# Attention row maxima from 32-row matmuls in four row quarters, reduced over four PSUM banks at once, with one projection bank and two stacks

**Profiler page.** The page is one execution under the profiler, slowest core; times in us unless marked ns, Lnnn a source line. Parts: engine busy times, 40 slices in busy tenths (PEclk is TensorE's granted clock), DMA queues, the critical chain, the costliest instruction groups (busy, mean ns, idle before and its releaser), DMA issues.

```text
span 982.5 us, 12043 instructions
## 1 busy us (share of the span) xinstructions
PE 955.0 (97%) x4400; PEld 702.0 (71%) x4400; DVE 649.2 (66%) x944; ACT 356.2 (36%) x573; POOL 317.3 (32%) x242
## 2 busy tenths in 40 slices
PE   7999999999999999999999999999999999999997
PEld 3675566666666665556777888888888888888886
DVE  5678877877787778783875576536754565457436
ACT  2435555555544555563322321222313113221120
POOL 4537766676667668975100000000000000000000
PEclk9999999999999999999999999999999999999999
DMA  6452423352335334321201201001101002010012
GB/s 235 107 130 66 108 66 86 86 150 66 86 77 150 75 87 120 128 75 43 108 1 43 68 19 44 1 0 43 44 1 43 1 12 75 0 43 11 33 43 86
DMA packets 27289, 65.41 MB, mean 67 GB/s; under 512 B 4768, under 2 KB 5024, under 8 KB 25440
## 3 DMA queue, kind: packets, MB, share of 16 engines
q1 hardware_dynamic: 26592, 64.25, 22.9%
q10 hardware_dynamic: 640, 0.39, 0.2%
HBM read 31.99 MB, written 7.34 MB: 40 GB/s over the span
## 4 chain that ended last, share of the span: by engine, by line
PE 86%; DVE 5%; POOL 5%; issue 2%; ACT 1%; DMA 1%; ACTq 0%; SPq 0%; POOLq 0%
PE bank L347 23%; PE bank L348 22%; PE bank L349 22%; PE bank L495 6%; PE bank L475 5%; PE bank L462 4%; POOL p_sum L743 4%; PE bank L451 1%; PE bank L508 1%; DVE neg_max L1007 1%; PE bank L445 1%; DVE x_in L987 1%; POOL rstd L697 1%; DMA x_in<-x_in 1%; DVE o_raw L1032 1%
## 5 line engine op out<-in xcount | busy, mean ns | idle before, releaser
L1007 DVE TENSOR_REDUCE neg_max<-bank 128x1 f32<-128x512 f32 x256 | 170.9, 674 | 78.7 <-PE bank L475 78.0
L857 ACT ACTIVATE probs<-bank 128x512 f32<-128x512 f32 x256 | 151.8, 597 | 173.5 <-PE bank L462 169.9
L743 POOL TENSOR_TENSOR p_sum<-p_sum,probs 128x512 f32<-128x512 f32 x128 | 175.6, 1394 | 16.9 <-ACT probs L857 15.9
L347 PE MATMUL bank<-xn2T_hi,gu_hi 128*128 128x512 f32 x384 | 149.7, 390 | 0.0
L349 PE MATMUL bank<-xn2T_hi,gu_lo 128*128 128x512 f32 x384 | 149.4, 389 | 0.0
L348 PE MATMUL bank<-xn2T_lo,gu_hi 128*128 128x512 f32 x384 | 149.4, 389 | 0.0
L1159 DVE TENSOR_TENSOR h<-bank,silu 128x512 f32<-128x512 f32 x60 | 41.1, 688 | 154.4 <-PE bank L349 154.2
L743 POOL TENSOR_TENSOR p_sum<-probs 128x512 f32<-128x512 f32 x64 | 83.0, 1317 | 100.0 <-PE bank L508 75.6
L462 PE MATMUL bank<-stack 97*128 97x512 f32 x256 | 103.8, 405 | 2.3 <-DMA stack<-row_max 2.1
L475 PE MATMUL bank<-stack 96*128 96x512 f32 x256 | 102.8, 403 | 3.0 <-DVE neg_max L1007 2.4
L347 PE MATMUL bank<-dn_hi,hT_hi 128*128 128x512 f32 x256 | 99.9, 390 | 4.1 <-DVE y L1167 2.1
(11 more groups left out here) (111 smaller groups left out, 1552.7 us busy)
## 6 DMA issues: line engine op xcount, KB each, us to landing
stack<-qk_parts SPq DMA_DIRECT2D x192, 128.0 KB, 2.3
gu_raw<-w_gu_in SPq DMA_DIRECT2D x16, 512.0 KB, 3.6
x_in<-x_in SPq DMA_DIRECT2D x8, 512.0 KB, 4.6
x_res<-x_in SPq DMA_DIRECT2D x16, 256.0 KB, 3.0
dn_raw<-w_down_in SPq DMA_DIRECT2D x4, 1024.0 KB, 5.0
x_dram<-x_res SPq DMA_DIRECT2D x12, 256.0 KB, 2.2
x_in<-x_dram SPq DMA_DIRECT2D x6, 512.0 KB, 6.5
y<-x_dram SPq DMA_DIRECT2D x3, 1024.0 KB, 7.7
```

The lines of the kernel that those rows point to most:

```text
L347: nc.tensor.matmul(dst, a_hi, b_hi, start=first, stop=False)
L743: nc.gpsimd.tensor_tensor(p_sum[:, j, :], a, probs[:, kt % 2, j, :], ALU.add)\
L857: nc.scalar.activation(probs[:, kt % 2, j, :], ps_s[u % 2][:], ACT.Exp, scale=SCALE)\
L1007: nc.vector.tensor_reduce(neg_max[:, n % 2, i:i + 1], ps_m[i % 2][:], AX.X, ALU.max, negate=True)\
```

**Timings so far.**

| | us |
|---|---|
| median of 3 runs | 986.5 (985.84 to 989.24) |
| the profiled execution | 984.3 |
| its span in the profile | 982.5 |
| TensorE matmul busy (PE) | 955.0 (97%) |
| VectorE busy (DVE) | 649.2 (66%) |
| ScalarE busy (ACT) | 356.2 (36%) |
| GpSimd busy (POOL) | 317.3 (32%), nearly all in the first 460 us |
| granted TensorE clock | 0.999 of full speed |

**Computes.**

```python
x = x + attention(layernorm(x))          # q, k, v, o: x @ (W + 0.5 * A @ B).T + b
#   scores = q k^T / sqrt(32); softmax over k; times v; 16 heads
h = silu(xn @ w_gate) * (xn @ w_up)      # xn = layernorm(x), 512 -> 2048
x = x + two_of_four(h) @ w_down          # keep the 2 largest |h| of every 4
```

**Change tried.** Maxima are computed from the high parts of q and k alone, straight from `qk_parts` where head j lies in partitions 32 j to 32 j + 31. Four heads' matmuls write four banks; one VectorE instruction reduces all four. The banks are 2 for scores, 4 for maxima, 1 for the values, 1 for projections. The transposed maxima, the LayerNorm transposes and the softmax sums use the maxima banks between two reductions; a ScalarE copy takes the sums out, and the reciprocal works from SBUF. There are two stacks and two `qk_parts`. Projections skip the first unit of every four.

```diff
-RING = 3
+RING = 2
-AHEAD = 5
+PROJECT_AT = {1: (0,), 2: (1,), 3: (2, 3)}
+MAX_UNIT, MAX_T_UNIT = 2, 12
+LN_AT = {0: (0, 1), 4: (2, 3)}
...
-            for w, key in enumerate(windows(n)):
+            for key in windows(n):
                 if key and key[0] != "gate":
-                    use(key, w % 2)
+                    use(key, 0)
...
-    return (n + 1, u + AHEAD) if u < UNITS - AHEAD else (n + 2, u + AHEAD - UNITS)
+    w = u // GH
+    return (n + 1, w + 1) if w < KK - 1 else (n + 2, 0)
...
-        ps_s, ps_m, ps_pj, ps_o, ps_x = banks[0:2], banks[2:4], banks[4:6], banks[6], banks[7]
+        ps_s, ps_m, ps_o, ps_pj = banks[0:2], banks[2:6], banks[6], (banks[7], banks[6])
+        ps_maxT, ps_ln, ps_sum = ps_m[0], (ps_m[1], ps_m[2]), ps_m[3]
...
-            def maxima(n, i):
-                j, t = i // TT, i % TT
...
-                nc.tensor.matmul(ps_m[i % 2][:], held[0:STACK, 0, j, t * P:(t + 1) * P], held[0:STACK, 1, j, :],
-                                 start=True, stop=True).then_inc(m_ready, 1)
+            def maxima(n, t):
+                pe.wait_ge(q_hi_done, n + 1)
+                pe.wait_ge(k_hi_done, n + 1)
+                if n or t:
+                    pe.wait_ge(m_done, TT * n + t)
+                if t == 0 and n:
+                    pe.wait_ge(maxT_done, n)
+                parts = parts_of(n)
+                for j in range(GH):
+                    rows = slice(j * HD, (j + 1) * HD)
+                    mm = nc.tensor.matmul(ps_m[j][:], parts[rows, Q_HI, t * P:(t + 1) * P], parts[rows, K_HI, :],
+                                          start=True, stop=True)
+                mm.then_inc(m_ready, 1)
...
             def sums(n):
...
+                elif n < NG - 2:
+                    pe.wait_ge(m_done, TT * (n + 2) + 2)
...
                 for u in range(UNITS):
                     scores(n, u)
-                    ahead, i = maxima_at(n, u)
-                    if ahead < NG:
-                        maxima(ahead, i)
...
+                    if slot == 1 and u in LN_AT:
+                        for t in LN_AT[u]:
+                            if n + 1 < NG:
+                                pe.wait_ge(m_done, TT * (n + 1) + 1 + u // GH)
+                            transpose_x(b + 1, t, ps_ln[t % 2])
+                    if u % GH == MAX_UNIT:
+                        ahead, t = maxima_at(n, u)
+                        if ahead < NG:
+                            if u < GH and slot == 1:
+                                pe.wait_ge(ln_done, TT * (b + 1) + 2)
+                            if u // GH == 1:
+                                if slot == 1:
+                                    pe.wait_ge(ln_done, TT * (b + 2))
+                                if n:
+                                    pe.wait_ge(sum_kept, n)
+                            maxima(ahead, t)
...
-                    key = windows(n)[u // KT]
-                    if key:
-                        project(key, u % KT)
+                    key = windows(n)[u // GH]
+                    if key and u % GH in PROJECT_AT:
+                        for c in PROJECT_AT[u % GH]:
+                            project(key, c)
...
+            def keep_sum(n):
+                act.wait_ge(sum_ready, n + 1)
+                if n:
+                    act.wait_ge(o_norm, n)
+                hi_of(recip[:], (ps_sum_last if n == NG - 1 else ps_sum)[:]).then_inc(sum_kept, 1)
...
-            def reduce(n, i):
-                dve.wait_ge(m_ready, UNITS * n + i + 1)
-                nc.vector.tensor_reduce(neg_max[:, n % 2, i:i + 1], ps_m[i % 2][:], AX.X, ALU.max, negate=True)\
+            def reduce(n, t):
+                dve.wait_ge(m_ready, TT * n + t + 1)
+                nc.vector.tensor_reduce(neg_max[:, n % 2, t:UNITS:TT], max_banks[:], AX.X, ALU.max, negate=True)\
                     .then_inc(m_done, 1)
...
             def reciprocal(n, part):
-                dve.wait_ge(sum_ready, n + 1)
-                at = slice(part * P, (part + 1) * P)
-                nc.vector.reciprocal(recip[:, at], ps_x[:, at]).then_inc(recip_done, 1)
+                dve.wait_ge(sum_kept, n + 1)
+                at = slice(part * L // 2, (part + 1) * L // 2)
+                nc.vector.reciprocal(recip[:, at], recip[:, at]).then_inc(recip_done, 1)
```

More of the change, by code:

```diff
@@ L32 @@
 LAST = BATCHES - 1
-RING = 3
+RING = 2
 STACK_DMAS = 16 * 3 * GH
 ADDS = (KK - 1) * GH
-AHEAD = 5
[L41 to L45, removed]
+PROJECT_AT = {1: (0,), 2: (1,), 3: (2, 3)}
+MAX_UNIT, MAX_T_UNIT = 2, 12
+RECIP_AT = ({5: 0, 7: 1}, {11: 0, 13: 1}, {5: 0, 7: 1}, {5: 0, 7: 1})
+NORM_AT = (8, 15, 8, 8)
+O_LO_AT = ({10: (1,)}, {}, {10: (2,), 13: (1,)}, {10: (1,)})
+BN_AT, AGGR_AT = {1: 0, 3: 1, 4: 2, 9: 3}, 11
+NORMALISE_AT = ({12: 0, 13: 1, 15: 2}, {1: 3})
+LN_AT = {0: (0, 1), 4: (2, 3)}
 LN1_PE_AT = {8: 0, 10: 1, 12: 2, 14: 3}
@@ L109, in block_kernel @@
         Q_HI, Q_LO, K_LO, K_HI = range(4)
-        qk_parts = sb("qk_parts", 128, [4, L], F32R)
-        qk_parts1 = sb("qk_parts1", 152, [4, L], F32R)
+        qk_parts = [sb(f"qk_parts{i}", 112 + 8 * i, [4, L], F32R) for i in range(2)]
         probs = sb("probs", 136, [2, GH, L])
@@ L157, in block_kernel @@
         y = [sb(f"y{c}", at, [TT, D]) for c, at in enumerate((152, 160, 184, 176))]
-        banks = [ctx.enter_context(nc.psum_tensor(f"bank{i}", [P, 512], F32)) for i in range(8)]
-        ps_s, ps_m, ps_pj, ps_o, ps_x = banks[0:2], banks[2:4], banks[4:6], banks[6], banks[7]
-        ps_lora = [[banks[i] for i in of] for of in ((0, 2, 6, 0), (1, 3, 7, 2)) * 2]
-        ps_gate0 = [banks[i] for i in (2, 3, 4, 5)]
+        banks = [ctx.enter_context(nc.psum_tensor(f"bank{i}", [P, 512], F32)) for i in range(2)]
+        max_banks = ctx.enter_context(nc.psum_tensor("max_banks", [P, GH, 512], F32))
+        banks += [max_banks[:, i, :] for i in range(GH)]
+        banks += [ctx.enter_context(nc.psum_tensor(f"bank{i}", [P, 512], F32)) for i in range(6, 8)]
+        ps_s, ps_m, ps_o, ps_pj = banks[0:2], banks[2:6], banks[6], (banks[7], banks[6])
+        ps_maxT, ps_ln, ps_sum = ps_m[0], (ps_m[1], ps_m[2]), ps_m[3]
+        ps_lora = [[banks[i] for i in of] for of in ((0, 2, 4, 0), (1, 3, 5, 2)) * 2]
+        ps_gate0, ps_ln1, ps_sum_last = banks[2:6], banks[7], banks[7]
+        ps_o_tail = (banks[6], banks[7], banks[4], banks[5])
         ps_gate, ps_up, ps_y = (banks[0], banks[2]), (banks[1], banks[3]), banks[4:8]
@@ L184, in block_kernel @@
         pv_done, psum_added = sem("pv_done"), sem("psum_added")
-        sum_ready, recip_done = sem("sum_ready"), sem("recip_done")
-        o_tail_ready, o_tail_free = [[sem(f"o_tail_{what}{t}") for t in range(2)] for what in ("ready", "free")]
+        sum_ready, sum_kept, recip_done = sem("sum_ready"), sem("sum_kept"), sem("recip_done")
+        o_tail_ready, o_tail_free = [[sem(f"o_tail_{what}{t}") for t in range(TT)] for what in ("ready", "free")]
         o_evac, o_norm = sem("o_evac"), sem("o_norm")
@@ L287, in _ @@
                     load_gu(0, 0)
-                if n + 2 < NG:
-                    stack(n + 2)
+                if 1 <= n < NG - 1:
+                    stack(n + 1)
                 if n == GROUPS * LAST + 1:
@@ L393, in project_o_tail @@
             def project_o_tail(t):
-                if t == 2:
+                if t == 0:
                     pe.wait_ge(o_evac, NG)
+                    pe.wait_ge(oT_lo_done, GROUPS * BATCHES)
+                elif t == 1:
+                    pe.wait_ge(sum_kept, NG)
                 else:
-                    pe.wait_ge(recip_done, 4 * NG)
+                    pe.wait_ge(silu_done, t + 1)
                 at = slice(t * P, (t + 1) * P)
                 for g in range(GROUPS):
-                    mm = three((ps_o, ps_x)[t - 2][:], oT_hi[:, g, at], oT_lo[:, g, at], w_hi[3][:, g, :],
+                    mm = three(ps_o_tail[t][:], oT_hi[:, g, at], oT_lo[:, g, at], w_hi[3][:, g, :],
                                w_lo[3][:, g, :], g == 0, g == GROUPS - 1)
-                mm.then_inc(o_tail_ready[t - 2], 1)
+                mm.then_inc(o_tail_ready[t], 1)
             def half_of_gate_up(dst, j, part, c, k):
@@ L420, in gate0 @@
             def gate0(j, k):
[L421 to L426, removed]
+                if k == 0 and j == 0:
+                    pe.wait_ge(maxT_done, NG)
+                if k == 0 and j == J - 1:
+                    pe.wait_ge(sum_kept, NG - 1)
                 mm = half_of_gate_up(ps_gate0[j], j, 0, 0, k)
@@ L463, in scores @@
                                  held[0:STACK + 1, 0, j, :], start=True, stop=True).then_inc(s_ready, 1)
[L465 to L484 removed]
+            def maxima(n, t):
[11 more added lines that the diff above has]
+                mm.then_inc(m_ready, 1)
+            def transpose_max(n):
+                pe.wait_ge(m_done, TT * (n + 1))
+                nc.tensor.transpose(ps_maxT[0:UNITS, 0:P], neg_max[:, n % 2, :], ident[:]).then_inc(maxT_ready, 1)
             def weigh(n, kt):
```

(145 more changed lines are left out.)

26 lines of the change are left out of this document (13 added, 13 removed).

**Estimate beforehand.** TensorE was taken to set the pace in the attention stage, busy for all 24.00 us of a group. The terms summed as 986.5 - 32 - 3 + 13 + 8 + 2 = 974.5 us; predicted 974, range 950 to 992 at 8 in 10.

**After the run.** The edit cost 1.8% of the run time.

The kernel became slower: 1005.82 us (median of 4 runs, 1003.72 to 1007.54) against 986.17 us before (also 4 runs), a ratio of 1.018 (95% interval 1.0146 to 1.0214). The forecast was 974 us, with 992 as the upper end of its range.

A forecast was written before the change was run, and what follows sets the result against it.

The forecast's parts named there:

- The bank waits: Attention groups: evacuation must fit one unit's pause with one projection bank; with shared maxima banks, 0.8 us a group, 13 us lost.
- The long reduction: VectorE in each group: one reduction over four banks takes about 2.4 us, on a single set of shared banks.
- The gain: Maxima in each group: overlapping row quarters at 0.45 us a step cut 3.8 us to 1.8, 32 us over sixteen groups.
- The rival of the prediction: Maxima steps: row quarters run one behind another, with the same 23 us of waits, giving 1006 us; slower had chance 0.20.
- the start: Before the first scores: 21 matmuls become five steps, gaining some 3 us.
- the second groups: Four second groups: transposes wait for the reduction and next maxima for LayerNorm copies, 2 us more each, 8 us lost.
- GpSimd: Late groups: with GpSimd busy 21.59 of 24 us they can hardly shrink, 2 us lost.

**Why the prediction was wrong.**

**Main cause.** The change left one PSUM bank for all projections of the attention stage, and TensorE, which runs in program order, cannot start a projection before ScalarE and VectorE have evacuated the one before it. In the changed kernel 24 of some sixty projections started over 0.2 us late, 24.1 us together; before it was one, by 0.3. By the distances between the starts of TensorE's matmuls (each less the usual distance of the same two operations, stretches at half clock left out) 40.3 us are lost ahead of the matmuls of projections in the sixteen groups, 11.8 before: 28.5 us more, against a span that grew by 23.2. With the maxima of two of the four heads left out, which frees two banks, the kernel took 991.62 us with one projection bank and 975.18 with a second, and the late starts went from 13.5 to 0.7 us. In that kernel those 16.4 us decide the sign: 1.003 times the kernel before with one bank, 0.988 with two. The full changed kernel has no bank to spare, so there a second bank was not tested. In the kernel before, a single projection bank (with the evacuations in the order of the changed kernel) cost only 7.6 us, with 994.3 us, where 20 to 30 were expected: the bank is dear beside the packed maxima, and why it costs less there was not measured by itself.

**The bank waits were seen and under-priced.** The prediction said that the evacuation (0.68 and 0.74 us) must fit into the pause of one unit, and allowed 0.8 us a group for it and for all waits on the maxima banks, 13 us. This is the step that failed: the late starts of projections alone took 24.1 us. It priced the evacuation as two instructions, and not as their place in two in-order queues. In a fourth group the projection started 1.77 us after the score ahead of it, where 0.23 is the pace: ScalarE had a copy of the sums and an exponential to do before it copied v. With that copy put earlier in the three fourth groups that have it, the eighth group fell from 26.66 to 24.00 us and the kernel to 997.92 us (1.011 times the kernel before, in place of 1.018), with the single bank still there.

**The long reduction feeds the same waits.** Its length was forecast well (2.4 us; 2.28 measured), though the 0.67 us of one reduction in the row that the prediction cites would have made it 2.7; its effect was not. Evacuations behind it come late: between 120 and 400 us ScalarE's evacuation of q and k waited 5.0 us for reductions, where before it waited for none. With two heads left out the reduction takes 1.22 us, the late starts of projections fall from 24.1 to 13.5 us, and the ratio from 1.018 to 1.0028, some 15 us. Not all of that is bank waits: the first scores also came 5.0 us earlier, 3.0 of them because the changed kernel had two stretches at half clock in its start. So the two parts, about 16 and 15 us, make up the loss against the 12 us that the kernel with two heads left out and two banks gains: -1.2 + 1.5 + 1.5 = 1.8%. GpSimd's stall and the half clock, told below, are in that last kernel as well, so they lie for the most part within its 12 us.

**The gain was real and smaller.** Row quarters overlap, as the prediction had hoped: four 32-row matmuls and the step to the next matmul took 0.44 us. The Trainium skill (TensorE: Matmul & The Clock Gate, Measured speedup vs the span model) gives 3.07 times for four such tiles. Overlap is what the trace shows, too, but in this mix of matmuls a step costs 0.64 us and not the 0.45 of the forecast, since 0.10 is lost between the score and the step and 0.10 behind the matmul that follows it. That is 0.94 / 0.64 = 1.5 times, and it puts the gain at 3.8 - 4 x 0.64 = 1.2 us a group in place of 2.0, 20 us in place of 32. With the maxima of two heads left out, where a step takes as long (1.09 us from the score to the second matmul behind the step, 1.10 with four heads), and two projection banks, a group without waits took 24.58 - 22.90 = 1.68 us less than before; what makes the rest of the 1.68 was not resolved. The rival of the prediction, quarters that run one behind another, did not happen; the time of 1006 us that it named was reached by another way, which is luck.

**The terms for the start, the second groups and GpSimd.** The start was to gain 3 us and took 3.3 more, with 3.0 lost at half clock. The second groups, where LayerNorm transposes share the maxima banks, were to lose 2 us more each. Three of the four got shorter (27.03 us before and 26.64 after in the third batch). GpSimd was to keep late groups from shrinking, at 2 us. It did something else: in one group its long run without a pause held a VectorE multiplication of two SBUF inputs for 9.01 us, TensorE waited 5.8 us behind it, and the group took 30.67 us for 24.41 before. With GpSimd made to pause there, the multiplication took 4.28 us, that wait fell to 0.9, the group to 25.25, and the kernel took 1001.13 us. The Trainium skill (SBUF — State Buffer, SBUF: two separate sides) says that a VectorE operation with two SBUF inputs and a GpSimd operation that reads SBUF exclude each other. The trace agrees: the multiplication ended 0.5 us after GpSimd's run in both kernels.

**What stays open: the clock.** TensorE ran 23.9 us of the changed kernel at half clock, which cost about 9.6 us by the distances between its matmuls; the prediction had no term for it. Between 415 and 421 us, ahead of the longest such stretch, TensorE was busy for 3.99 of 6.0 us, and between 340 and 345.9, ahead of another, for 4.63 of 5.9. But the waits for the bank do not explain it alone. With two projection banks, where those waits are gone, 13.7 us were still at half clock; the kernel before with one projection bank, which has such waits, had 3.4 us. The five kernels with 32-row matmuls had four to six such stretches, the two without had none and one. By the same distances they cost, in the profiled executions, 9.3 us with two heads left out and one bank, and 7.0 with two banks. So some 2 of the 16.4 us put down to the bank may be the clock's, and hardly any of the 15 put down to the reduction. What lowers the clock was not separated.

**What to carry to other kernels.**

Before PSUM banks are moved to pack small matmuls, price what the bank had been doing: a second accumulation bank hid the whole path to its release here, which is the queue ahead of the evacuation on an in-order engine and not only the evacuation. Where a bank must be single, look for what stands in front of each evacuation, as moving one copy ahead of two exponentials gave 7 us here. Four packed matmuls between full-array ones lost 0.10 us on the way in and 0.10 behind the next matmul here, and two packed ones as much, so a step has to be priced with its neighbours.

**What was unexpected of the hardware.**

- A VectorE multiplication with two SBUF inputs waited for a whole run of back-to-back GpSimd instructions (9.01 us in place of 0.7 to 1.8), not for one of them. It is not always so: in the kernel before one of 0.73 us (at 218.44 us) ran inside a GpSimd run of 10.1 us without a pause, and in the changed kernel one of 0.69 us (at 119.34) inside a run of 16 us. In both the GpSimd instruction that started just after it took 1.75 us in place of 1.29. Which engine wins was not settled.
- The granted clock fell for stretches of 3.4 us, and once 6.8, in a kernel where TensorE is busy 94% of the span, and did so even at 35.3 us behind 5.3 us without any idle time of TensorE (0.50 of full speed from there to 38.7 us).
